# First attention of a decoder kernel: queries, keys and values projected with tokens as rows, rotated along the free axis and turned by TensorE

## The chip, the cores and the metric

The program runs on all 8 cores of one Trainium2 chip, one launch, two sequences per core and no exchange between cores. The metric is the device time of the slowest core, in microseconds (us), as a median over runs. A core has TensorE (PE, with its weight loads as PEld), VectorE (DVE), ScalarE (ACT), GpSimd (POOL) and SyncE (SP), which here only issues DMAs. TensorE's granted clock is shown as a share of 2.4 GHz: 1.00 is 2.4 GHz and 0.50 is 1.2 GHz. Cores 0 to 3 are one die, 4 to 7 the other.

## The reference, cut to what matters

Two decoder layers follow each other; the change lies in the first attention of the first layer alone. Cut to that:

```python
q = (x @ Wq).reshape(B, T, 16, 32)      # 16 heads of two halves q1, q2 of 16
k = (x @ Wk).reshape(B, T, 4, 32)       # 4 key heads, each used by 4 query heads
v = (x @ Wv).reshape(B, T, 4, 32)
q1, q2, k1, k2 = rope of each half      # pairs (2i, 2i+1): o1 = x1*c - x2*s, o2 = x1*s + x2*c
s1 = einsum('bhtd,bhsd->bhts', q1, k1) * scale + causal_mask ; s2 likewise
a1, a2 = softmax(s1), softmax(s2)
lam  = exp(sum(lq1*lk1)) - exp(sum(lq2*lk2)) + LAMBDA_INIT
diff = a1 - lam * a2
out  = group norm of einsum('bhts,bhsd->bhtd', diff, v) ; out @ Wo
x = layernorm(x + out) ; then a convolution layer, a mixture of experts, and the second layer
```

T is 128 tokens, D is 256, B is 2 per core.

## The kernel before, in words

Every engine has one queue of instructions, written out by hand; semaphores order them across engines. There is no scheduler: what stands in the block of an engine (from line 1889 on) is the order in which it runs.

**Projections** (`projections0`). One item is a batch entry b and a column group n: n = 0 are the keys, n = 1 to 4 the queries of head group n - 1. For each item `project` makes four matmuls (line 318) with the weights stationary and the 128 tokens moving: two for the 128 columns and two for their rotation partners, so the weight matrix holds each column twice (11 tiles of 128 columns with the values). The result has columns on partitions and tokens along the free axis. On DVE `rotate` multiplies 128x256 in PSUM with cosine and sine (line 254), `add` adds the halves (line 261), and `mask_keys` (line 266) writes the keys of b twice, each time with the other half zeroed. Items 0 to 2 run first; the others are spread over the units of the attention by the table `items`. The values of both b are projected in unit 6 (line 327) and copied in unit 6 (line 294).

**Attention units** (`heads0`). There are 8 units k, four per batch entry. In unit k, PE writes the causal bias (line 451, two matmuls of 512 columns, bf16) and four score matmuls (line 459) into one of two pairs of PSUM banks, `s_all`; the pair is written again two units later, when ACT has read it. DVE takes the negated row maxima (line 398), ACT makes 8 exponentials with sums (line 391), DVE the reciprocal and the factor (lines 418, 428), POOL multiplies 128x1024 (line 381), DVE adds pairs (`a_diff`, line 438), PE transposes `a_diff` three units later (line 471), and DVE or ACT copies that (line 402). In a unit DVE's order is: maximum of k, items, reciprocal and factor of k-1, sum of k-2.

**Around it.** DVE also makes the two sums of lambda (`dve_lambda`) ahead of unit 0 and the sign row (`dve_sign`, three instructions) in unit 0. POOL first makes four products of 128x1024 for the later convolution (`pool_pairs`, line 674), with the small `pool_rows` after the second; SP waits for `pool_rows` before it loads the 2 MB convolution matrix. After the last unit ACT's next instruction is the first copy of the convolution (line 694, `c_Y`); so its start is the end of the last unit's exponentials. All that follows waits in a chain on these units. `keep_clock` makes matmuls of ones for nothing but activity.

## Time and profile before

| | |
|---|---|
| median of 3 runs | 228.75 us (227.67 to 229.99) |
| the profiled execution's own time | 226.3 us |
| its span, slowest core (core 7) | 224.5 us |
| spans of the 8 cores | 216.1 to 224.5 us |
| PE busy over the span | 192.3 us (86%) |
| DVE busy | 171.9 us (77%) |
| ACT busy | 109.0 us (49%) |
| POOL busy | 122.6 us (55%) |
| PE in the chain that ended last | 47% |
| line 318 (projections), PE, 80 records | 13.0 us |
| line 459 (scores), PE, 64 records | 13.1 us |

A float32 matmul is two records in the trace. Timelines are read as: start, duration, engine, line, operation, out<-in with shapes, count; the bracket at the end tells how long the engine stood idle before, and what released it. The time that matters for a change in the first attention is not the busy sum, but when each core is through with the eight units, for the slowest core ends the run.

### The profile page before, as it was taken

To read this page: it belongs to the slowest core of one execution; us is meant where nothing else is said; L and a number is where in the kernel's file an instruction comes from. 1 tells how busy PE (TensorE), PEld (TensorE's weight loads), DVE (VectorE), ACT (ScalarE), POOL (GpSimd) and SP (SyncE) were. 2 spreads that over 40 slices of the span, in tenths; PEclk is the share of its full clock that TensorE was granted. 3 is DMA by queue.
4 is the path that set the end of the run, shared out by engine and by line. 5 is a ranking of instruction groups with operands and counts; after the bars stand their busy time and mean duration, and the time that the engine had idled before them with its cause. 6 is when DMAs were issued, how large, how long until landed. Compare 5 with 4: busy or idle time off the path is not lost.

```text
span 224.5 us, 4089 instructions; the slowest of 8 cores (216.1 to 224.5 us)
## 1 busy us (share of the span) xinstructions
PE 192.3 (86%) x1322; PEld 166.1 (74%) x1322; DVE 171.9 (77%) x401; ACT 109.0 (49%) x363; POOL 122.6 (55%) x130
## 2 busy tenths in 40 slices
PE   6776999989955999999798979999999998757871
PEld 6442765667845999999687969999999997644750
DVE  0597679985489549469667899798999977699874
ACT  2035659877622074065341775777776846132020
POOL 3285175766585619469533367657758752155221
PEclk9995599999996799999999999999999999999998
DMA  5786991000400059974995448978978000000001
GB/s 128 189 234 192 251 315 47 0 0 3 140 0 1 4 113 242 347 216 66 237 246 181 139 144 275 246 206 305 278 185 331 10 0 4 0 0 0 3 0 47
DMA packets 19845, 29.90 MB, mean 133 GB/s; under 512 B 3024, under 2 KB 9456, under 8 KB 19824
## 3 DMA queue, kind: packets, MB, share of 16 engines
q1 hardware_dynamic: 19824, 29.64, 45.7%
q8 instruction: 11, 0.18, 0.3%
q14 instruction: 10, 0.08, 0.1%
HBM read 29.34 MB, written 0.29 MB: 132 GB/s over the span
## 4 chain that ended last, share of the span: by engine, by line
PE 47%; DVE 21%; DMA 17%; issue 5%; POOL 5%; SPq 3%; ACT 1%; DVEq 0%; POOLq 0%
DMA a_wv_raw<-in_a_wv 15%; PE scores L85 12%; PE scores L459 4%; PE bank L1005 4%; PE bank L318 4%; PE bank L748 3%; PE scores L74 3%; PE bank L1395 2%; DMA p_w<-in_a_w 2%; DVE X L137 2%; POOL ln_rstd L165 2%; PE scores L451 2%; PE bank L471 1%; DVE ln_stats L117 1%; SPq L1113 1%
## 5 line engine op out<-in xcount | busy, mean ns | idle before, releaser
L391 ACT ACTIVATE a_probs<-scores,a_negmax 128x128 f32<-128x128 f32 x64 | 22.5, 381 | 9.5 <-DVE a_negmax L398 9.5
L381 POOL TENSOR_TENSOR a_scaled<-a_probs,a_factor 128x1024 f32<-128x1024 f32 x8 | 17.5, 2182 | 13.2 <-DVE a_factor L428 13.2
L848 POOL TENSOR_TENSOR m_w_lo<-m_w_raw,m_w_hi 128x1024 fp32r<-128x1024 f32 x8 | 19.9, 2490 | 8.3 <-ACT m_w_hi L840 7.8
L1160 POOL TENSOR_TENSOR a_w_lo<-a_w_full,a_w_hi 128x512 fp32r<-128x512 f32 x16 | 20.9, 1309 | 6.0 <-ACT a_w_hi L1150 6.0
L165 POOL TENSOR_TENSOR ln_rstd<-ln_var_eps,minus_half 128x1 f32<-128x1 f32 x12 | 6.9, 585 | 28.3 <-DVE ln_var_eps L125 28.2
L1232 POOL TENSOR_TENSOR a_normed<-a_probs,a_recip 128x256 f32<-128x256 f32 x16 | 11.4, 710 | 19.9 <-DVE a_recip L1293 19.8
L1253 ACT ACTIVATE a_probs<-scores,a_negmax 128x128 f32<-128x128 f32 x32 | 11.5, 365 | 16.7 <-DVE a_negmax L1282 16.7
L1135 DVE TENSOR_TENSOR a_w_full<-a_w_raw 128x512 f32<-128x512 f32 x16 | 17.3, 1080 | 2.8 <-DMA a_w_raw<-in_a_w 2.8
L1888 PE MATMUL scores<-ones 128*128 128x128 f32 x112 | 16.0, 292 | 1.1 <-DVE ones L2032 1.1
L1888 PEld LDWEIGHTS scores<-ones 128*128 128x128 f32 x112 | 15.0, 206 | 1.2 <-DVE ones L2032 1.1
L318 PEld LDWEIGHTS bank<-p_xT,p_w 128*128 128x128 f32 x80 | 11.2, 219 | 6.2 <-DMA p_w<-in_a_w 4.3
L318 PE MATMUL bank<-p_xT,p_w 128*128 128x128 f32 x80 | 13.0, 316 | 3.2 <-DMA p_w<-in_a_w 2.6
L85 PE MATMUL scores<-XTh,m_w_hi 128*128 128x256 f32 x64 | 13.6, 294 | 1.6 <-DVE m_hid L963 1.6
L177 ACT ACTIVATE XTh<-bank 128x256 fp32r<-128x256 f32 x6 | 2.3, 385 | 25.5 <-PE bank L171 25.2
L391 ACT ACTIVATION_READ_ACCUMULATOR a_probs<-scores,a_negmax 128x1 f32 x64 | 14.1, 221 | 0.0
L1168 POOL TENSOR_TENSOR a_wv_lo<-a_wv_full,a_wv_hi 128x256 fp32r<-128x256 f32 x16 | 14.0, 878 | 0.0
L85 PE MATMUL scores<-XTh,a_w_hi 128*128 128x256 f32 x64 | 14.0, 300 | 0.0
L459 PE MATMUL scores<-p_kz,p_Q 32*128 32x256 f32 x64 | 13.1, 479 | 0.4
L1192 DVE TENSOR_TENSOR a_o_lo<-a_o_full,a_o_hi 128x256 fp32r<-128x256 f32 x16 | 12.9, 807 | 0.0
L1140 DVE TENSOR_TENSOR a_wv_full<-a_wv_raw 128x256 f32<-128x256 f32 x16 | 11.1, 691 | 2.4 <-DMA a_wv_raw<-in_a_wv 2.4
L963 DVE TENSOR_TENSOR m_hid<-m_act_g,scores 128x256 f32<-128x256 f32 x16 | 6.2, 416 | 8.5 <-ACT m_act_g L889 8.4
L85 PE MATMUL scores<-XTh,a_w_lo 128*128 128x256 f32 x64 | 12.6, 278 | 0.0
(245 smaller groups left out, 624.0 us busy)
## 6 DMA issues: line engine op xcount, KB each, us to landing
a_w_raw<-in_a_w SPq DMA_DIRECT2D x16, 512.0 KB, 5.8
m_w_raw<-in_m_w SPq DMA_DIRECT2D x8, 512.0 KB, 9.8
a_wv_raw<-in_a_wv SPq DMA_DIRECT2D x8, 512.0 KB, 6.9
a_o_raw<-in_a_wo SPq DMA_DIRECT2D x16, 256.0 KB, 4.2
c_toep<-c_rows_dram SPq DMA_DIRECT2D x1, 2048.0 KB, 11.5
m_w_down<-in_m_down SPq DMA_DIRECT2D x8, 256.0 KB, 5.9
p_w<-in_a_w SPq DMA_DIRECT2D x5, 256.0 KB, 5.3
n_wo<-in_a_wo SPq DMA_DIRECT2D x1, 512.0 KB, 4.5
```

The source lines that it names most:

```text
L85: last = nc.tensor.matmul(out, weights[i](n), x[k](n), start=(i == k == n == 0), stop=(k == 1 and n == tiles - 1))
L318: last = nc.tensor.matmul(proj_ps[i % 2][:, half * T:(half + 1) * T], w[:, dt, c], xT[:, dt, tokens(b)], start=(dt == 0), stop=(dt == DT - 1))
L381: nc.gpsimd.tensor_tensor(scaled[:, u % 2, :, :], probs[:, u % 3, :, :], factor[:, u % 2, :].unsqueeze(2).broadcast_to([P, R, T]), ALU.mult)\
L391: nc.scalar.activation(probs[:, k % 3, r, :], s_all[k % 2][:, r * T:(r + 1) * T], ACT.Exp, bias=negmax[:, k % 2, r:r + 1], accum_out=sums[ ...
L459: nc.tensor.matmul(banks[h][:, i * 2 * T:(i + 1) * 2 * T], Q[c, b, j, :], kz[c, b, :, :].rearrange("p r s -> p (r s)"), start=False, stop= ...
L848: nc.gpsimd.tensor_tensor(w_lo[:, e % RING, :, :], w_raw[:, e % RAW, :, :], w_hi[:, e % RING, :, :].bitcast(F32), ALU.subtract).then_inc(w ...
L1135: nc.vector.tensor_tensor(w_full[:, h % 2, :, :], w_raw[:, h % RAW, :, 0, :], w_raw[:, h % RAW, :, 1, :], ALU.mult)\
L1160: nc.gpsimd.tensor_tensor(w_lo[:, h % RING, :, :], w_full[:, h % 2, :, :], w_hi[:, h % RING, :, :].bitcast(F32), ALU.subtract).then_inc(wl ...
L1168: nc.gpsimd.tensor_tensor(wv_lo[:, c % 2, dt, :], wv_full[:, dt, :], wv_hi[:, c % 2, dt, :].bitcast(F32), ALU.subtract).then_inc(wvlo_done, 1)
L1192: nc.vector.tensor_tensor(o_lo[:, h % RING, :], o_full[:, h % 2, :], o_hi[:, h % RING, :].bitcast(F32), ALU.subtract).then_inc(olo_done, 1)
L1253: nc.scalar.activation(probs[:, k % 2, b, :], scores_of(k)[:, b * T:(b + 1) * T], ACT.Exp, bias=negmax[:, k % 2, b:b + 1], accum_out=sums[ ...
L1888: nc.tensor.matmul(banks[2][:, 0:P], env["ones"][:, :], env["ones"][:, :], start=True, stop=True)
```

## The change

Tokens become the rows. `xT` is stationary and the weights move: per batch entry two matmuls of 512 columns (`project`: keys and queries 0 to 2) and two of 256 (`project_rest`: query 3 and values). The partner columns are gone from the weight matrix (6 tiles of 128 columns). On DVE, `rope` multiplies by sine into SBUF and by cosine in place in PSUM, then adds half against half along the free axis into `rows`; the keys' two halves go to two rows that were zeroed at the start (`dve_zero`). PE turns `rows` in two groups of three (`turn`), ACT copies them to `kq` (`act_copy`) and copies the values (`act_values`). All of batch entry 0 is done ahead of unit 0, all of entry 1 in units 0 to 2. The sign row is made on POOL after the first product, and the four products are reordered, the last going behind the fifth multiply of the units; the convolution waits for the products by halves. Rotation table, identity and lambdas are issued on ACT's DMA queue. The host lays out weights and `xT` in the order in which they are loaded.

```diff
 def projections0(nc, m, env, inp):
+    WIDE, REST = 4 * P, 2 * P
+    PARTS = {0: (0, 2 * P), 1: (2 * P, 4 * P), 2: (0, P)}
     def sync(sp):
-        load(sp, 0)
-        load_x(sp, 0)
-        load(sp, 1)
-        sp.dma_start(trig[:, :, :], inp["trig"]).then_inc(const_in, 16)
-        sp.dma_start(row_mask[:, :], inp["row_mask"]).then_inc(const_in, 16)
-        load(sp, 2)
-        load_x(sp, 1)
+        for b in range(B):
+            sp.dma_start(xT[:, :, tokens(b)], inp["xT"][b]).then_inc(x_in[b], 16)
+            if b == 0:
+                for dt in range(DT):
+                    sp.dma_start(w[:, dt, 0:WIDE], inp["a0_w"][dt]).then_inc(w_in[dt], 16)
+                sp.dma_start(w[:, :, WIDE:WIDE + REST], inp["a0_w_rest"]).then_inc(rest_in, 16)
+    def act_load(act):
+        act.dma_start(trig[:, :, :, :], inp["trig"]).then_inc(const_in, 16)
+        act.dma_start(ident[:, :], inp["ident"]).then_inc(env["ident_in"], 16)
+        act.dma_start(lam_in[:, :, :].rearrange("p a d -> p (a d)"), inp["lambdas"].partition_broadcast(P))\
+            .then_inc(lam_in_done, 16)
+    def rope(dve, b, i):
...
+        nc.vector.tensor_tensor(groups(swapped[:, 0:width], i), groups(source(i), i), table(1, i), ALU.mult)\
+            .then_inc(times_sin, 1)
+        dve.wait_ge(times_sin, n + 1)
+        nc.vector.tensor_tensor(groups(source(i), i), groups(source(i), i), table(0, i), ALU.mult)\
+            .then_inc(times_cos, 1)
+        dve.wait_ge(times_cos, n + 1)
...
+            for a in range(2):
+                for h in range(2):
...
+                    last = nc.vector.tensor_tensor(*heads, ALU.add)
+            last.then_inc(roped, 1)
...
+        for a in range(2):
+            last = nc.vector.tensor_tensor(halves_of(out, a), halves_of(source(i)[:, start:width], a),
+                                           halves_of(swapped[:, start:width], 1 - a), ALU.add)
+        last.then_inc(roped, 1)
-    def dve_sign(dve):
+    def pool_sign(pool):
...
+    def project(pe, b):
+        pe.wait_ge(x_in[b], 16)
+        if b:
+            pe.wait_ge(roped, ROPES * (b - 1) + ROPED[1])
+        for dt in range(DT):
+            pe.wait_ge(w_in[dt], 16)
+            last = nc.tensor.matmul(wide_ps[:, 0:WIDE], xT[:, dt, tokens(b)], w[:, dt, 0:WIDE],
+                                    start=(dt == 0), stop=(dt == DT - 1))
+        last.then_inc(projected, 1)
+    def turn(pe, b, part):
...
+        pe.wait_ge(roped, ROPES * b + (ROPED[0] if part == 0 else ROPED[2]))
...
+        for n in range(3):
+            last = nc.tensor.transpose(out[:, n * T:(n + 1) * T], rows[:, b, 3 * part + n, :], ident[:, :])
+        last.then_inc(turned, 1)
 the convolution's first matmuls
-            pe.wait_ge(paired, 2 * LB)
             pe.wait_ge(h0["exped"], (h0["units"] - 1) * h0["rows"])
+        if h % NP == 0:
+            pe.wait_ge(paired, LB * (h // NP + 1))
 GpSimd
-            for mb in range(LB):
-                for half in range(2):
-                    cv["pool_pairs"](pool, mb, half)
-                    if (mb, half) == (0, 1):
-                        cv["pool_rows"](pool)
+            cv["pool_pairs"](pool, 0, 0)
+            pr["pool_sign"](pool)
+            cv["pool_pairs"](pool, 1, 0)
+            cv["pool_rows"](pool)
+            cv["pool_pairs"](pool, 0, 1)
             o0["pool_gains"](pool)
             for k in range(h0["units"] + 1):
                 h0["pool"](pool, k)
+                if k == 5:
+                    cv["pool_pairs"](pool, 1, 1)
 ScalarE
-            pr["act"](act)
+            pr["act_load"](act)
+            pr["act_copy"](act, 0, 0)
+            pr["act_lambda"](act)
+            pr["act_copy"](act, 0, 1)
+            pr["act_values"](act, 0)
             for k in range(h0["units"]):
                 h0["act"](act, k)
+                if k in (1, 2):
+                    pr["act_copy"](act, 1, k - 1)
+                if k == 2:
+                    pr["act_values"](act, 1)
```

On TensorE, from the first projections on, there stood before (`p_w` are the weights, `scores<-causal` the bias, `scores<-p_kz,p_Q` the scores of a unit):

```order
L318 MATMUL bank<-p_xT,p_w 128x128 x12
L451 MATMUL scores<-causal,ident_b 128x512 x2
L459 MATMUL scores<-p_kz,p_Q 128x256 x4
L318 MATMUL bank<-p_xT,p_w 128x128 x4
L451 MATMUL scores<-causal,ident_b 128x512 x2
L459 MATMUL scores<-p_kz,p_Q 128x256 x4
L318 MATMUL bank<-p_xT,p_w 128x128 x4
L451 MATMUL scores<-causal,ident_b 128x512 x2
```

and now there stands at the same place of the changed kernel:

```order
L332 MATMUL bank<-p_w,p_xT 128x512 x2
L342 MATMUL bank<-p_w,p_xT 128x256 x2
L355 MATMUL bank<-ident,p_rows 128x128 x6
L482 MATMUL scores<-causal,ident_b 128x512 x2
L490 MATMUL scores<-p_kq 128x256 x4
L332 MATMUL bank<-p_w,p_xT 128x512 x2
L342 MATMUL bank<-p_w,p_xT 128x256 x2
L482 MATMUL scores<-causal,ident_b 128x512 x2
L490 MATMUL scores<-p_kq 128x256 x4
L355 MATMUL bank<-ident,p_rows 128x128 x3
L482 MATMUL scores<-causal,ident_b 128x512 x2
```

All six transposes of entry 0 now stand ahead of the first scores, and both projections of entry 1 stand between the scores of units 0 and 1.

On VectorE, from the first rotation to the second row maximum, before:

```order
L254 TENSOR_TENSOR p_rot<-bank,p_trig 128x256
L261 TENSOR_TENSOR p_Q<-p_rot 128x128
L279 TENSOR_TENSOR p_lam_prod<-p_lam_in 128x32
L281 TENSOR_REDUCE p_lam_sum<-p_lam_prod 128x2
L398 TENSOR_REDUCE a_negmax<-scores 128x8
L286 MEMSET sign 128x4
L287 TENSOR_TENSOR p_lam_dif<-p_lam_exp 128x1
L289 TENSOR_SCALAR sign<-p_lam_dif 128x4
L254 TENSOR_TENSOR p_rot<-bank,p_trig 128x256
L261 TENSOR_TENSOR p_Q<-p_rot 128x128
L398 TENSOR_REDUCE a_negmax<-scores 128x8
```

and now, from the second row maximum on, which is that of unit 1 (`p_swapped` is the product with the sine, `p_rows` the rotated rows):

```order
L430 TENSOR_REDUCE a_negmax<-scores 128x8
L269 TENSOR_TENSOR p_swapped<-bank,p_trig 128x256
L272 TENSOR_TENSOR bank<-bank,p_trig 128x256
L291 TENSOR_TENSOR p_rows<-bank,p_swapped 128x16x8 x2
L269 TENSOR_TENSOR p_swapped<-bank,p_trig 128x128
L272 TENSOR_TENSOR bank<-bank,p_trig 128x128
L291 TENSOR_TENSOR p_rows<-bank,p_swapped 128x8x8 x2
L450 RECIPROCAL a_recip<-a_sums 128x8
L460 TENSOR_TENSOR a_factor<-a_recip,sign 128x8
L430 TENSOR_REDUCE a_negmax<-scores 128x8
```

The three sign instructions have left VectorE, and two of the three rotation steps of entry 1 stand between the row maxima of units 1 and 2.

On GpSimd, after the two constants, the changed kernel has this row of instructions (before it was: two products, the rows, two products, gain and offset, eight multiplies):

```order
L705 TENSOR_TENSOR c_pairs<-c_C 128x8x128
L307 MEMSET sign 128x4
L308 TENSOR_TENSOR p_lam_dif<-p_lam_exp 128x1
L310 TENSOR_SCALAR sign<-p_lam_dif 128x4
L705 TENSOR_TENSOR c_pairs<-c_C 128x8x128
L690 TENSOR_TENSOR c_kernel_rows<-c_kernel_rows,c_d_rows 16x1
L705 TENSOR_TENSOR c_pairs<-c_C 128x8x128
L564 TENSOR_SCALAR n_gain<-n_gn_w 128x4
L565 TENSOR_SCALAR n_offset<-n_gn_b 128x4
L413 TENSOR_TENSOR a_scaled<-a_probs,a_factor 128x1024 x5
L705 TENSOR_TENSOR c_pairs<-c_C 128x8x128
L413 TENSOR_TENSOR a_scaled<-a_probs,a_factor 128x1024 x3
```

The last product moved from ahead of the units to between the fifth and the sixth multiply.

## Rows read from the trace of the kernel before

**Rows 1.** Spans and granted clocks of two cores.
```profile
core 1: 223.8 us, clock 0.936
core 7: 224.5 us, clock 0.958
```
**Rows 2.** Chain that ended last, core 7: start, us, what.
```profile
30.53 0.43 PE scores L451 x2
30.96 1.42 PE scores L459 x8
32.38 1.09 PE bank L318 x8
33.47 0.44 PE bank L471 x4
...
51.87 0.43 PE scores L688 x2
```
**Rows 3.** Timeline of ACT, core 7: unit 0, unit 4 (first, last), end of units, a copy.
```profile
14.87 0.37 ACT L391 ACTIVATE a_probs<-scores,a_negmax 128x128 f32<-128x128 f32 x1 [0.93 <-DVE a_negmax L398]
...
33.67 0.37 ACT L391 ACTIVATE a_probs<-scores,a_negmax 128x128 f32<-128x128 f32 x1 [0.47 <-DVE a_negmax L398]
...
36.34 0.24 ACT L391 ACTIVATION_READ_ACCUMULATOR a_probs<-scores,a_negmax 128x1 f32 x1
...
46.55 0.64 ACT L694 ACTIVATE c_Y<-scores 128x512 f32<-128x512 f32 x1
47.97 0.59 ACT L402 COPY a_diffT<-bank 128x512 f32<-128x512 f32 x1 [0.78 <-DVE a_diffT L402]
```
**Rows 4.** Timeline of ACT, core 5: unit 0 and end of units.
```profile
14.88 0.37 ACT L391 ACTIVATE a_probs<-scores,a_negmax 128x128 f32<-128x128 f32 x1 [0.93 <-DVE a_negmax L398]
...
41.24 0.64 ACT L694 ACTIVATE c_Y<-scores 128x512 f32<-128x512 f32 x1
```
**Rows 5.** Timeline of ACT, core 1: end of units.
```profile
43.81 0.64 ACT L694 ACTIVATE c_Y<-scores 128x512 f32<-128x512 f32 x1
```
**Rows 6.** Timeline of PE, core 7: second projection, scores of unit 2 at half clock.
```profile
6.46 1.16 PE L318 MATMUL bank<-p_xT,p_w 128*128 128x128 f32 x8 [0.71 <-DMA p_w<-in_a_w]
...
19.02 1.01 PE L451 MATMUL scores<-causal,ident_b 128*128 128x512 bf16 x2 [2.42 <-DVE p_Q L261]
19.96 2.53 PE L459 MATMUL scores<-p_kz,p_Q 32*128 32x256 f32 x8
```
**Rows 7.** Timeline of PE, core 1: second projection.
```profile
7.07 1.62 PE L318 MATMUL bank<-p_xT,p_w 128*128 128x128 f32 x8 [1.50 <-DMA p_w<-in_a_w]
```
**Rows 8.** Timeline of DVE, core 7.
```profile
8.65 0.29 DVE L261 TENSOR_TENSOR p_Q<-p_rot 128x128 f32<-128x128 f32 x1
9.72 0.42 DVE L254 TENSOR_TENSOR p_rot<-bank,p_trig 128x256 f32<-128x256 f32 x1 [0.78 <-PE bank L318]
...
11.59 1.89 DVE L279 TENSOR_TENSOR p_lam_prod<-p_lam_in 128x32 f32<-128x32 f32 x1
...
32.41 1.23 DVE L398 TENSOR_REDUCE a_negmax<-scores 128x8 f32<-128x1024 f32 x1 [0.58 <-PE scores L459]
...
34.95 0.68 DVE L438 TENSOR_TENSOR a_diff<-a_scaled 128x512 f32<-128x512 f32 x1
...
47.80 2.00 DVE L438 TENSOR_TENSOR a_diff<-a_scaled 128x512 f32<-128x512 f32 x1
```
**Rows 9.** Timeline of DVE, core 4: the same product of lambda.
```profile
14.07 0.18 DVE L279 TENSOR_TENSOR p_lam_prod<-p_lam_in 128x32 f32<-128x32 f32 x1
```
**Rows 10.** Timeline of POOL, core 7.
```profile
9.61 3.82 POOL L674 TENSOR_TENSOR c_pairs<-c_C 128x1024 f32<-128x1024 f32 x2 [6.99 <-DMA c_C<-in_c_ctx]
...
47.36 1.90 POOL L381 TENSOR_TENSOR a_scaled<-a_probs,a_factor 128x1024 f32<-128x1024 f32 x1 [0.50 <-DVE a_factor L428]
```
**Rows 11.** Stretches of 1 us, core 7: PE, PEld, DVE, ACT, POOL busy, PEclk, DMA.
```profile
18.00:19.00 1.00, 0.00 (x0) 0.01 (x1) 0.97 (x4) 0.00 (x0) 0.64 (x3) 0.50 0.08 2
...
27.00:28.00 1.00, 1.00 (x5) 0.49 (x4) 0.97 (x4) 0.00 (x0) 0.28 (x1) 0.50 1.01 366
```

More of the change, by code:

```diff
@@ L269, in dve_first, with source, table @@
[L269 to L275 removed]
+    def source(i):
+        ps = rest_ps if i == 2 else wide_ps
+        lo, hi = PARTS[i]
+        return ps[:, lo:hi]
+    def table(kind, i):
+        if i == 0:
+            return trig[:, kind, :, :].unsqueeze(2).broadcast_to([P, 2, 2 * KV0, DH0])
+        n = (PARTS[i][1] - PARTS[i][0]) // DH0
+        return trig[:, kind, 1:2, :].broadcast_to([P, n, DH0])
@@ L277, in dve_lambda, with dve_zero @@
+    def dve_zero(dve):
+        nc.vector.memset(rows[:, :, 0:2, :], 0.0).then_inc(zeroed, 1)
     def dve_lambda(dve):
@@ L322, in project_values @@
-    def project_values(pe):
-        pe.wait_ge(w_in[NW], 16)
-        pe.wait_ge(roped, ITEMS)
-        for b in range(B):
-            for dt in range(DT):
-                last = nc.tensor.matmul(v_ps[:, b * P:(b + 1) * P], xT[:, dt, tokens(b)], w[:, dt, columns(NW)],
-                                        start=(dt == 0), stop=(dt == DT - 1))
-        last.then_inc(v_projected, 1)
-    items = {0: [3], 1: [4], 2: [5, 6], 3: [7], 4: [8], 5: [9]}
-    return dict(sync=sync, sync_rest=sync_rest, act=act, rotate=rotate, add=add, mask_keys=mask_keys,
-                dve_first=dve_first, dve_lambda=dve_lambda, dve_sign=dve_sign, dve_values=dve_values,
-                pool_const=pool_const, project=project, project_values=project_values, items=items, early=EARLY,
-                kz_done=kz_done, added=added, v_done=v_done, lam=lam, rows=NW)
+        if b:
+            pe.wait_ge(roped, ROPES * (b - 1) + ROPED[1])
@@ L340, in heads0, with act_values @@
+    def act_values(act, b):
+        act.wait_ge(roped, ROPES * b + ROPED[2])
+        nc.scalar.copy(V[:, b, :], rest_ps[:, P:2 * P]).then_inc(v_done, 1)
+    return dict(sync=sync, act_load=act_load, act_lambda=act_lambda, act_copy=act_copy, act_values=act_values,
+                rope=rope, dve_zero=dve_zero, dve_lambda=dve_lambda, pool_sign=pool_sign, pool_const=pool_const,
+                project=project, project_rest=project_rest, turn=turn, copied=copied, v_done=v_done, lam=lam)
 def heads0(nc, m, env, p0):
-    ident, bank, V, sign, Q, kz = (env[n] for n in ("ident", "bank", "V", "sign", "Q", "kz"))
+    ident, bank, V, sign, kq = (env[n] for n in ("ident", "bank", "V", "sign", "kq"))
```

208 lines of the change are left out of this document (100 added, 108 removed).

## The prediction

> **What bounds the kernel now.** I read the spans of the cores first: they lie between 216.1 and 224.5 us, and the run ends with core 7, closely followed by core 1 [rows 1]. Then the chain of waits of core 7. From 28 us to 42 us it stays on TensorE alone and repeats four pieces, 0.43 for the bias, 1.42 for the scores, 1.09 for one projection, 0.44 for the transposes [rows 2]: 3.38 us for each attention unit, without a gap. So a unit with a projection in it is bound by TensorE. Third, ACT's timeline. The exponentials of a unit take 2.91 us (36.34 + 0.24 - 33.67), unit 0 starts at 14.87, and the eight units end at 46.55 [rows 3]: 31.7 us. Core 5, which kept the full clock, needs 26.4 (14.88 to 41.24) [rows 4]; core 1 ends them at 43.81 [rows 5]. The difference is mostly the clock of TensorE. After 2.42 us of idleness on core 7 the bias took 1.01 and the score matmuls 2.53 [rows 6], the granted clock was 0.50 and was still so at 27 us [rows 11]. What follows the units waits for them, so I take it to shift as a whole.
>
> **The opening of the new kernel.** Times on core 7, full clock. (a) `project` needs the third load. Before, the third transfer of the queue let PE go at 6.46 [rows 6], with the same 640 KB ahead; on core 1 at 7.07 [rows 7]. I take 6.4. The longer pieces may bring it forward and the ACT queue's loads may hold it, so 5.7 to 7.9 by estimate. (b) The second matmul of 512 columns: 256 columns cost 0.43 [rows 2], so 0.86, with the latency 1.0: result at 7.4. (c) `rope`: a multiply of 128x256 takes 0.42 [rows 8], 0.45 with the wait for its result; small adds lie below the 0.29 of a 128x128 add [rows 8]; I take 0.10 to 0.21 for their issue. Step 0 (two multiplies, six adds) 1.7, step 1 1.4, step 2 (128 wide) 1.0, together 4.1. (d) lambda 0.4. Rotated at 11.9. (e) Three transposes 0.33 (0.11 each [rows 2]), bias 0.43, scores 1.42, with latencies scores at 14.2. (f) Maximum and handover 1.26 (32.41 to 33.67 [rows 3, 8]). Unit 0 starts at X = 15.5, against 14.87 [rows 3]. The projection work saved on PE does not help here: the first scores now stand behind all rotation of entry 0, since `turn` of the second group stands ahead of them.
>
> Two things come on top. **Clock**: PE idles from about 9.5 (first turn) to 11.95, 2.4 us, as long as the idleness that cost core 7 its clock [rows 6, 11]. At 0.50 the 2.2 us of turn, bias and scores become 4.4 at most; I take +1.5, bounds 0 and 2.2. **The hold by GpSimd**: the product of lambda took 1.89 while a product of GpSimd ran, and 0.18 when none did [rows 8, 9]; a rotation multiply, which reads PSUM, took its 0.42 in the same stretch [rows 8, 10]. So the new adds, with one operand in PSUM, are free of it, but `dve_lambda` is ready near 9.1 and the first product starts when `c_C` lands, 9.61 before [rows 10], perhaps a little sooner since it is issued sooner. I take a third of the hold, +0.5, bounds 0 and 1.8.
>
> All our rows show GpSimd first and VectorE held until the instruction's end. The Trainium skill (SBUF — State Buffer, section "SBUF: two separate sides") says that the shared port pair goes whole to whichever of the two started first. By the row alone lambda would pay 1.8, by that rule nothing if it starts 0.1 us ahead; the sum would be 1.3 us higher or 0.5 lower.
>
> **From X on, full clock.** Scores of unit 0 end at X - 1.3.
> - Unit 1: PE first makes both projections of entry 1, 4 x 0.43 + 2 x 0.43 = 2.6, then 1.85 of bias and scores: exponentials at X + 4.4. ACT idles 1.5.
> - Unit 2: DVE has the maximum of 1 (1.15), rope steps 1 and 2 (2.4), reciprocal and factor 0.35, and only then the maximum of 2: X + 8.3.
> - Unit 3: the first multiply of GpSimd starts at X + 7.1 and takes 1.90 [rows 10]; the second is ready and follows at once; VectorE's sum of unit 0 is released by the end of the first, comes after the start of the second and is held, as at 47.80, where it took 2.00 for 0.68 [rows 8, 10]. Without that X + 12.0 (ACT's two copies, 0.8 by the 0.59 of a larger one [rows 3], stand ahead), with it X + 12.9.
> - Units 4 to 6: bound by ACT (2.85) or by the loop of two units over `s_all`: wait, bias half 0.25, scores 1.42, maximum 1.26, exponentials 2.91 give 6.0 per two. X + 15.8, 18.8, 21.6.
> - Unit 7: the last product is now between multiplies 5 and 6, 1.9 (two in 3.82 [rows 10]), and the factor of unit 5, an instruction with two SBUF operands, is held until it ends: maximum of 7 about 1.2 late. X + 25.9, end X + 28.7. Before, these products ran ahead of the units and cost sign and lambda.
>
> The steady beat falls from 3.38 to 3.0, 0.38 for each of some five units, 1.9; the first three units and the two holds take more. Against the 26.4 of core 5 this is +2.3. Costed at nothing: fewer bytes of weights (covered by what is loaded for later stages; loads are not waited for between 13 us and the units' end), `dve_zero` (while DVE waits for loads; uncovered 0.5), `pool_sign` (GpSimd waits for the first factor; uncovered 0.8), and the ACT copies of entry 0 (ahead of unit 0; uncovered 1.2).
>
> **Sum.** End of units 15.5 + 1.5 + 0.5 + 28.7 = 46.2 on core 7, where it was 46.55: -0.3. On core 1 the loads come 0.6 later: 46.8, where it was 43.81 [rows 5]: +3.0, span 226.8. Core 1 becomes the slowest, 2.3 over the 224.5 of now. The profiled execution took 226.3, so 228.6; the median of the runs is 228.75, so **231.0**. The likeliest case's own range is 229.5 to 233.
>
> **Rivals.**
> - *The clock holds and lambda is not held.* Core 5 is for it, whose units took 26.4 and never ran slow [rows 4]; against it stands an idleness as long as the one of [rows 6]. Then the end of units is 44.2 (core 1 44.8), slowest span 224.8: 229.0, no change.
> - *The clock stays at 0.50 long*, as the 9 us of core 7 [rows 11]. Then PE's work up to the scores of unit 1, 6.7, is at half speed, some 4.5 late in all, and with a full hold +1.3 more on the one core that ends the run: span 229 to 231, 234.5. Against it: it needs both on a core that is already late.
> - *Faster: the shorter beat wins.* Were the rope steps and the sums hidden (no hold in unit 3 or 7, and rotation steps of entry 1 short enough to fit between maxima), the units after the first would come every 3.0: end X + 4.4 + 6 x 3.0 + 2.9 = X + 25.3, with X = 15.5 40.8 on core 7 and 41.4 on core 1. Slowest span about 221.4: 225.7. For it: every projection has left the chain of [rows 2], and sign has left VectorE. Against it: maximum plus steps 1 and 2 plus factor is 3.9 on VectorE by its rows. It decides if less than 1 us of the 3.4 of starts, steps and holds remains.
> - *The change does nothing here* can't be: rotation, order and layout all change on the path.
>
> **Chances.** Forecast case 0.45, clock holds 0.24, long half clock 0.15, faster 0.16. About 1% is what a measurement of this kernel can tell from no change: 226.5 to 231.0. The forecast case lies across the upper bound, some 0.24 above it; with the long half clock 0.39 slower. Of the faster case 0.14 lies below 226.5. The rest, 0.47, is within. The range 226.5 to 234.5 leaves out most of the faster case and the tail above.
>
> **What would show each step.** ACT's first exponential near 15.5 at full clock and up to 17.5 with half clock; that of unit 1 4.4 later, VectorE's maximum of unit 2 behind eight rotation instructions; the sum of unit 0 at about 2.0 us instead of 0.68; the factor of unit 5 at 1 us or more beside a product; granted clock 0.50 from about 11 us; the beat of units 4 to 6 near 3.0. The prediction is wrong if the third load lands before 5.7, if the sum of unit 0 gets in ahead of the second multiply, or if what follows the units does not shift with them.

## The result, and the profile after

The changed kernel takes **241.25 us** (median of 4 runs, 239.38 to 242.51), the kernel before 228.21 in the runs beside it: a ratio of 1.063, 95% interval 1.055 to 1.072. Some executions of either kernel run in a slower state at a lower granted clock, so here and below a time is the median of all runs, while ratios and mean spans use the fast ones alone, and every profiled execution is a fast one but that of e12. The forecast was 231.0 with a range to 234.5, so the result is slower than anything in the range. The profiled execution took 240.34 us, with a span of 238.5.

The page of the changed kernel (busy time of PE, its granted clock in 40 slices of 6 us, and the chain by engine and line):

```profile
PE 202.3 (85%) x1262; PEld 167.1 (70%) x1262; DVE 165.2 (69%) x408; ACT 110.4 (46%) x369; POOL 123.1 (52%) x133
...
PEclk9655965558999679999985999999999999999998
...
PE 55%; DVE 20%; DMA 10%; POOL 6%; issue 5%; ACT 2%; SPq 1%; DVEq 0%; POOLq 0%
```

The first ten digits of PEclk are the opening and the attention units. Below, the spans; compare [rows 1].

```profile
core 4: 230.1 us, clock 0.915
...
core 7: 238.5 us, clock 0.881
```

ACT on core 7, the first exponential of units 0, 1, 2, then 4 to 7, and the first convolution copy, which marks the end of the units; compare [rows 3]:

```profile
20.44 0.37 ACT L423 ACTIVATE a_probs<-scores,a_negmax 128x128 f32<-128x128 f32 x1 [3.93 <-DVE a_negmax L430]
...
27.79 0.37 ACT L423 ACTIVATE a_probs<-scores,a_negmax 128x128 f32<-128x128 f32 x1 [4.45 <-DVE a_negmax L430]
...
31.68 0.37 ACT L423 ACTIVATE a_probs<-scores,a_negmax 128x128 f32<-128x128 f32 x1 [0.62 <-DVE a_negmax L430]
...
40.73 0.37 ACT L423 ACTIVATE a_probs<-scores,a_negmax 128x128 f32<-128x128 f32 x1 [2.81 <-DVE a_negmax L430]
...
45.09 0.37 ACT L423 ACTIVATE a_probs<-scores,a_negmax 128x128 f32<-128x128 f32 x1 [1.46 <-DVE a_negmax L430]
...
49.45 0.37 ACT L423 ACTIVATE a_probs<-scores,a_negmax 128x128 f32<-128x128 f32 x1 [1.46 <-DVE a_negmax L430]
...
53.81 0.37 ACT L423 ACTIVATE a_probs<-scores,a_negmax 128x128 f32<-128x128 f32 x1 [1.46 <-DVE a_negmax L430]
...
56.56 0.64 ACT L726 ACTIVATE c_Y<-scores 128x512 f32<-128x512 f32 x1
```

Unit 0 starts at 20.44, where 15.5 to 17.5 was foreseen; the last four units come every 4.36 us, where 3.0 was foreseen. The end is at 56.56 instead of 46.55. Over the eight cores it moved from 43.5 to 56.7 on average (the mean of the starts of that copy), 13.2 us, while the mean span grew by 15.7 in the two profiled executions (220.0 to 235.8). So most of the time is lost in this stage.

**The opening.** TensorE on core 7, up to the scores of unit 0; compare [rows 6]:

```profile
6.56 1.10 PE L332 MATMUL bank<-p_w,p_xT 128*128 128x512 f32 x2 [2.57 <-DMA p_w<-in_a_w]
8.32 2.07 PE L332 MATMUL bank<-p_w,p_xT 128*128 128x512 f32 x2 [0.66 <-DMA p_w<-in_a_w]
10.18 1.91 PE L342 MATMUL bank<-p_w,p_xT 128*128 128x256 f32 x4
12.25 0.88 PE L355 MATMUL bank<-ident,p_rows 128*128 128x128 f32 x3 [0.15 <-DVE p_rows L291]
14.92 0.90 PE L355 MATMUL bank<-ident,p_rows 128*128 128x128 f32 x3 [1.80 <-DVE p_rows L291]
15.62 1.06 PE L482 MATMUL scores<-causal,ident_b 128*128 128x512 bf16 x2
16.61 2.53 PE L490 MATMUL scores<-p_kq 32*128 32x256 f32 x8
```

The first half of the weights lets TensorE go at 6.56. The second half comes at 8.32, and by then a half takes 2.07 instead of 1.10: the clock is already at half on this core, before the idleness that the prediction blamed. Cores 2 and 5 show the same. On core 0 the second half came at 9.30 after 1.50 of idleness:

```profile
9.30 2.08 PE L332 MATMUL bank<-p_w,p_xT 128*128 128x512 f32 x2 [1.50 <-DMA p_w<-in_a_w]
```

The other cores differ. On cores 0, 1, 3, 4 and 6 the first projection has the length of the half clock from its start (3.75 for both halves on core 3), although the granted clock on record there is 1.00; what made it slow stays open. On cores 1, 3, 4 and 6 the first turn was fast again (0.52 to 0.68), and the clock fell in or right behind the standstill of 2.0 to 2.4 us that follows, which is the one that the prediction named. Core 1:

```profile
12.66 0.52 PE L355 MATMUL bank<-ident,p_rows 128*128 128x128 f32 x3 [0.53 <-DVE p_rows L291]
15.32 0.90 PE L355 MATMUL bank<-ident,p_rows 128*128 128x128 f32 x3 [2.15 <-DVE p_rows L291]
```

**The units.** TensorE on core 7 from the first turn of a unit's result on:

```profile
35.00 1.11 PE L502 MATMUL bank<-ident,a_diff 128*128 128x128 f32 x4 [1.54 <-ACT p_kq L360]
35.91 1.06 PE L482 MATMUL scores<-causal,ident_b 128*128 128x512 bf16 x2
36.90 2.53 PE L490 MATMUL scores<-p_kq 32*128 32x256 f32 x8
39.36 1.11 PE L502 MATMUL bank<-ident,a_diff 128*128 128x128 f32 x4
```

And stretches of core 7 (stretch, length, PE busy and instructions, granted clock, DMA share, GB/s):

```profile
12.00:16.00 4.00, 2.05 (x8) 0.50 0.11 16
...
24.00:28.00 4.00, 3.95 (x21) 0.92 0.84 237
28.00:31.00 3.00, 1.52 (x11) 1.00 1.01 251
31.00:34.00 3.00, 2.42 (x10) 0.57 0.95 331
...
38.00:42.00 4.00, 3.95 (x16) 0.50 0.00 0
```

TensorE is busy without a gap, with three pieces a unit where there were four in [rows 2], and yet it is slower than before: 4.36 against 3.38. Bias, scores and turn take 1.06, 2.53 and 1.11 with their latencies, which is their length at 1.2 GHz. The clock came back near 24 us, fell again after a standstill of 1.4 us at 29 to 30 us and stayed at 0.50 until near 55 us, when the first matmuls of the convolution were running. On all eight cores the matmuls of the second projection are slow, those of units 1 and 2 fast, and those of units 4 to 7 slow at a granted clock of 0.50 (for core 0 the record has 1.00 up to 32 us, but the lengths are the same). Ahead of unit 4 stands a wait that the prediction doesn't have: at 35.00 TensorE had waited 1.54 us for `p_kq`, ACT's copy of the second batch's queries (0.54 to 1.68 over the cores).

### The profile page after: what moved, and what is told of

It reads as the page before. It is cut to its first block, busy times and chain, and to the rows that moved or that the text cites. A ratio compares the mean times of both kernels' runs of the same rounds, so it can differ in the third digit from the quotient of the medians.

```text
span 238.5 us, 3973 instructions; the slowest of 8 cores (230.1 to 238.5 us)
## 1 busy us (share of the span) xinstructions
PE 202.3 (85%) x1262; PEld 167.1 (70%) x1262; DVE 165.2 (69%) x408; ACT 110.4 (46%) x369; POOL 123.1 (52%) x133
## 4 chain that ended last, share of the span: by engine, by line
PE 55%; DVE 20%; DMA 10%; POOL 6%; issue 5%; ACT 2%; SPq 1%; DVEq 0%; POOLq 0%
PE scores L85 14%; DMA a_wv_raw<-in_a_wv 7%; PE scores L490 6%; PE bank L1037 5%; PE scores L74 4%; PE bank L1427 3%; PE bank L502 3%; DMA p_w<-in_a_w 3%; PE bank L332 2%; DVE X L137 2%; POOL ln_rstd L165 2%; PE scores L482 2%; POOL m_w_lo L880 2%; PE scores L1398 2%; PE bank L1417 2%
## 5 line engine op out<-in xcount | busy, mean ns | idle before, releaser
L413 POOL TENSOR_TENSOR a_scaled<-a_probs,a_factor 128x1024 f32<-128x1024 f32 x8 | 17.6, 2201 | 22.0 <-DVE a_factor L460 21.9
L1264 POOL TENSOR_TENSOR a_normed<-a_probs,a_recip 128x256 f32<-128x256 f32 x16 | 11.4, 710 | 19.0 <-DVE a_recip L1325 18.9
L430 DVE TENSOR_REDUCE a_negmax<-scores 128x8 f32<-128x1024 f32 x8 | 9.8, 1224 | 15.7 <-PE scores L490 15.7
L490 PE MATMUL scores<-p_kq 32*128 32x256 f32 x64 | 17.5, 631 | 0.4
L85 PE MATMUL scores<-XTh,m_w_hi 128*128 128x256 f32 x64 | 14.3, 306 | 3.8 <-DVE m_hid L995 3.8
L490 PEld LDWEIGHTS scores<-p_kq 32*128 32x128 f32 x64 | 7.3, 268 | 10.9 <-PE scores L490 5.5
L1200 POOL TENSOR_TENSOR a_wv_lo<-a_wv_full,a_wv_hi 128x256 fp32r<-128x256 f32 x16 | 14.5, 906 | 0.0
L85 PEld LDWEIGHTS scores<-XTh,m_w_hi 128*128 128x128 f32 x64 | 10.5, 197 | 4.2 <-issue 4.0
L85 PE MATMUL scores<-XTl,m_w_hi 128*128 128x256 f32 x64 | 13.0, 286 | 0.0
L85 PE MATMUL scores<-XTh,m_w_lo 128*128 128x256 f32 x64 | 13.0, 286 | 0.0
## 6 DMA issues: line engine op xcount, KB each, us to landing
c_toep<-c_rows_dram SPq DMA_DIRECT2D x1, 2048.0 KB, 13.1
```

What stands on the lines that cost most here:

```text
L85: last = nc.tensor.matmul(out, weights[i](n), x[k](n), start=(i == k == n == 0), stop=(k == 1 and n == tiles - 1))
L413: nc.gpsimd.tensor_tensor(scaled[:, u % 2, :, :], probs[:, u % 3, :, :], factor[:, u % 2, :].unsqueeze(2).broadcast_to([P, R, T]), ALU.mult)\
L490: nc.tensor.matmul(banks[h][:, i * 2 * T:(i + 1) * 2 * T], kq[c, b, 2 + j, :], kq[c, b, 0:2, :].rearrange("p r s -> p (r s)"), start=False ...
L1200: nc.gpsimd.tensor_tensor(wv_lo[:, c % 2, dt, :], wv_full[:, dt, :], wv_hi[:, c % 2, dt, :].bitcast(F32), ALU.subtract).then_inc(wvlo_done, 1)
```

## The experiments

Theories. **A**: the half clock of TensorE carries most of the loss, in the units above all. **B**: the late start (loads, rotation on VectorE, order on TensorE) carries it. **C**: the wait for the copies. **D**: the loads of ACT's queue hold up the weights. The spans of the cores differ by up to 8 us within one execution (216.1 to 224.5 before), with the landing of the weights among other things, and the time is that of the slowest of eight; so the table also gives the mean span over all cores of the runs compared, which is steadier. Unit 0 and end of the units are means over the eight cores of one profiled execution. e1 to e4 ran on one chip and e5 to e12 on another; the kernel before, run beside them, has a mean span of 221.6 on the first and 222.5 to 222.7 on the second, so a difference of 1 us across the two groups is no finding.

| kernel | time, us | ratio to before | mean span | unit 0 | end of units |
|---|---|---|---|---|---|
| before | 227.8 to 229.7 | 1 | 221.6 to 222.7 | 15.5 | 43.5 |
| changed | 241.25 | 1.063 (1.055 to 1.072) | 235.5 | 21.0 | 56.7 |
| e1 short matmuls everywhere | 233.97 | 1.026 (1.015 to 1.037) | 226.0 | 19.2 | 47.6 |
| e2 in the opening only | 239.26 | 1.051 (1.039 to 1.063) | 232.3 | 20.0 | 54.0 |
| e3 in the units only | 233.59 | 1.028 (1.017 to 1.039) | 228.4 | 21.0 | 51.5 |
| e4 banks exchanged | 241.12 | 1.058 (1.047 to 1.069) | 235.2 | 21.3 | 55.6 |
| e5 scores first | 237.85 | 1.045 (1.030 to 1.060) | 231.3 | 18.2 | 52.8 |
| e6 = e1 + e4 + e5 | 228.94 | 1.011 (0.987 to 1.035) | 223.4 | 16.8 | 44.6 |
| e7 loads held back | 241.13 | 1.062 (1.050 to 1.073) | 235.7 | 19.5 | 54.7 |
| e8 before, short matmuls | 229.94 | 1.004 (0.998 to 1.011) | 223.2 | 15.7 | 44.9 |
| e9 = e6, pairs ahead | 229.07 | 1.002 (0.998 to 1.007) | 223.5 | 17.1 | 44.3 |
| e10 = e9, unit 1 ahead | 232.16 | 1.011 (1.005 to 1.017) | 224.9 | 16.8 | 45.4 |
| e11 = e6 without e4 | 232.94 | 1.018 (1.011 to 1.026) | 225.0 | 16.8 | 45.4 |
| e12 = e10, loads held back | 233.50 | 1.014 (1.006 to 1.022) | 226.0 | | |

### e1, e2, e3: keeping TensorE at work

e1 is the whole of this edit, e2 the part ahead of the dots (the opening), e3 the part behind them (the units). In `project` the 4 short matmuls go between the two halves; that part of the edit is not shown.

```diff
-            keep_clock(6)
-            pr["project"](pe, 0)
+            keep_clock(14)
+            pr["project"](pe, 0, lambda: keep_clock(4))
             pr["project_rest"](pe, 0)
+            keep_clock(3)
             pr["turn"](pe, 0, 0)
+            keep_clock(8)
             pr["turn"](pe, 0, 1)
...
+                if k == 2:
+                    keep_clock(5, 4)
                 if k in (1, 2):
                     pr["turn"](pe, 1, k - 1)
+                if k >= 3:
+                    keep_clock(6 if k == 3 else 2, 6)
                 h0["pe"](pe, k)
```

> The changed kernel with short matmuls on the constant ones, whose results nobody reads, wherever TensorE stands still in the opening (14 of 128x128 ahead of the first projection, 4 between its two halves, 3 and 8 ahead of the two turns of the first batch) and in the first attention's units (5 ahead of the second batch's last turn, 6 ahead of the first turn of a unit's result, 2 ahead of each later one). Nothing else is changed. Theory A (the half clock carries the loss: TensorE's four pieces of a unit take .85, 1.20, 1.26 and 1.04 us at a granted clock of 0.50 and make the beat of 4.36): the granted clock stays near 1.0 from the scores of the first unit on, the beat of units 4 to 7 comes down to 3.0 to 3.4 us, the end of the units from 56.6 to 45 to 48 us on the slowest core, and the time to 229 to 233 us. Theory B (the late weights and the chain over VectorE carry it): the end of the units stays above 54 us and the time within 2 us of 241.

> Only the short matmuls of the opening; the units as in the changed kernel. Theory A: the second half of the first projection, the bias and the first scores go at the full clock (first scores 1.5 instead of 2.5 us, the exponentials of the first unit start at 18 to 19 instead of 20.4 us), and 1.5 to 3 us come off the time; the half clock of units 4 to 7 stays, as TensorE still stands still ahead of the turns there. Theory B: under 1 us comes off.

> Only the short matmuls of the units; the opening as in the changed kernel. Theory A: the first exponentials stay at 20.4 us, the clock does not fall again near 32 us, the beat of units 4 to 7 is 3.0 to 3.4 instead of 4.36 us, and 5 to 8 us come off the time (233 to 236). Theory B: the beat is set by VectorE and ScalarE and stays over 4 us, the time within 2 us of 241.

e3 took 7.1 us off the mean span (235.5 to 228.4) and 7.7 off the time. Its TensorE on core 7, the same place as above, with the two short matmuls of each unit in line 1919 (they count as x4, as the two of 512 columns above also do):

```profile
34.31 0.66 PE L502 MATMUL bank<-ident,a_diff 128*128 128x128 f32 x4 [0.82 <-ACT p_kq L360]
34.80 0.59 PE L482 MATMUL scores<-causal,ident_b 128*128 128x512 bf16 x2
35.33 1.49 PE L490 MATMUL scores<-p_kq 32*128 32x256 f32 x8
36.74 0.71 PE L1919 MATMUL bank<-ones 128*128 128x128 f32 x4
37.29 0.60 PE L502 MATMUL bank<-ident,a_diff 128*128 128x128 f32 x4
```

and two stretches of it:

```profile
20.00:24.00 4.00, 4.00 (x8) 0.51 1.06 298
...
42.00:46.00 4.00, 3.90 (x26) 1.00 0.00 0
```

More work in the unit, and a beat of 2.98 (34.31 to 37.29) instead of 4.36: bias 0.59 for 1.06, scores 1.49 for 2.53, turn 0.60 for 1.11. The exponentials of units 4 to 7 come 2.93, 3.13 and 3.72 apart. Theory A holds for the units. What e3 does not separate is which of its short matmuls matter: 11 fill the standstills ahead of units 3 and 4, and two more go into each unit behind them, so whether the clock fell for the standstill or could not come back for the lighter units is not shown (e9 holds the clock with one a unit). e2 took 3.2 off the mean span, though the interval of its ratio (1.039 to 1.063) overlaps that of the changed kernel; the units still fell to half clock, as this stretch of its core 1 shows:

```profile
36.00:40.00 4.00, 3.96 (x14) 0.50 0.42 161
```

e1 took 9.5 off. With its clock full from start to end on six of eight cores (on cores 3 and 4 it fell once, between 10 and 22 us), the units last 28.4 us from unit 0's start to their end (47.6 - 19.2), about as long as the 28.0 before; the 3.7 us by which unit 0 is late is what remains. This is the share of theory B, less what the short matmuls themselves held up: on core 7 they kept the first projection until 7.10, where the changed kernel began it at 6.56. The time of e1 does not show its gain over e3: in three of its four runs one core ended 4.0 to 7.4 us behind the next (core 3 in the profiled one, where the weights came late).

### e4: the wait for the copies

```diff
-    kT_ps, qT_ps = bank[5], bank[4]
+    kT_ps, qT_ps = bank[4], bank[5]
...
-            if u == 0:
-                pe.wait_ge(p0["copied"], 2 * B)
+            if u < 2:
+                pe.wait_ge(p0["copied"], 2 * B - 1 + u)
```

> The banks of the key turns and the query turns are exchanged, so that the first turn of a unit's result waits for the copy of the keys of the second batch and the next one for that of the queries, where the changed kernel lets the first wait for both. Theory C (this wait of 1.54 us at 35 us, ahead of the scores of unit 4, is one of the missed terms): the wait goes, unit 4's exponentials start 1 to 1.5 us earlier than 40.7 us, and 1 to 2 us come off the time. Theory A: the beat of units 4 to 7 stays 4.36 at a granted clock of 0.50, so that no more than those 1 to 2 us can come off. Rival: the copy of the keys is no earlier than needed, and nothing changes within 0.5 us.

The wait is gone, and the turn starts behind the scores (core 7 of e4):

```profile
31.54 2.53 PE L490 MATMUL scores<-p_kq 32*128 32x256 f32 x8
34.01 1.11 PE L502 MATMUL bank<-ident,a_diff 128*128 128x128 f32 x4
34.91 1.06 PE L482 MATMUL scores<-causal,ident_b 128*128 128x512 bf16 x2
```

Unit 4 starts and the units end 1.1 us earlier, but the mean span moved by 0.3 only, and the time not at all. So the wait is real and what it is worth at the half clock stays open. What the exchange is worth at the full clock, e11 tells.

### e5: the scores of unit 0 ahead of the second turn

```diff
             pr["turn"](pe, 0, 0)
+            h0["pe_scores"](pe, 0)
             pr["turn"](pe, 0, 1)
             for k in range(h0["units"]):
-                h0["pe_scores"](pe, k)
+                if k:
+                    h0["pe_scores"](pe, k)
```

> The changed kernel with the scores of unit 0 ahead of the turn of the first batch's query rows on TensorE (they need only the first turn, which holds both key rows and the first query row). Theory B1 (the order on TensorE puts the scores behind the last part of the rotation on VectorE): the exponentials of unit 0 start at 17.5 to 18.5 us instead of 20.4 to 21.9, the end of the units falls from 56.7 by 1.5 to 2.5 us, and the mean span over cores from 235.7 to 233.5 to 234. Theory A (half clock): the beat of units 4 to 7 stays 4.36. Rival: unit 1 waits for the second projection at the half clock, so that an earlier unit 0 is given back at once and the end moves under 0.5 us.

Unit 0 starts 2.8 us earlier and the mean span is 4.2 shorter, more than expected. The end of the units moved by 3.9, where 1.5 to 2.5 was expected. The order on TensorE alone thus cost about 2.8 at the start (2.4 at the full clock, from 19.2 in e1 to 16.8 in e11): the scores need only the keys and the first query row, which are turned at 12.25, and stood behind the rotation of rows that they don't read.

### e6: together

e1, e4 and e5 together, with 4 short matmuls between the first turn and the scores and the five ahead of the second batch's turn in the other bank.

> All short matmuls of the opening and of the units, the exchanged banks, and the scores of unit 0 ahead of the second turn, together. With the short matmuls alone unit 0's exponentials started at 19.2 us (mean of the cores), the units ended at 47.6 us and the mean span was 226.0 us; the kernel before has 15.5, 43.5 and 221.9 us. Theory: the scores ahead bring 2 to 2.5 us and the banks up to 1 us, which now is no longer hidden by the beat at the half clock: exponentials from 16.7 us, end of the units at 44.5 to 45.5 us, mean span 222.5 to 224 us, time 228 to 231 us. Rival: VectorE, which rotates the second batch between the units, takes the gain back, and the end stays above 46.5 us and the time above 232 us.

228.94 us: of the 13 us in the mean span 0.7 is left (223.4 against 222.7 for the kernel before in the same runs). The interval of its ratio, 0.987 to 1.035, is wide; e9 has more runs. The predicted hold of VectorE by GpSimd now shows. VectorE, then GpSimd, on core 7 of e6:

```profile
38.02 1.34 DVE L462 TENSOR_TENSOR a_factor<-a_recip,sign 128x8 f32<-128x8 f32 x1
```

```profile
37.43 1.90 POOL L707 TENSOR_TENSOR c_pairs<-c_C 128x1024 f32<-128x1024 f32 x1
```

The factor of 8 columns takes 1.34 instead of 0.16 and ends with the product (37.43 + 1.90 = 39.33; 38.02 + 1.34 = 39.36). The Trainium skill (SBUF — State Buffer, section "SBUF: two separate sides") gives the shared ports whole to whichever starts first, and these rows agree. In the changed kernel itself the factor of unit 5 stood behind a copy on VectorE and came only as the product ended (48.12 + 1.90 = 50.02), so it took 0.16:

```profile
50.00 0.16 DVE L460 TENSOR_TENSOR a_factor<-a_recip,sign 128x8 f32<-128x8 f32 x1
```

```profile
48.12 1.90 POOL L705 TENSOR_TENSOR c_pairs<-c_C 128x1024 f32<-128x1024 f32 x1
```

### e7: the loads of ACT's queue held back

```diff
         act.dma_start(trig[:, :, :, :], inp["trig"]).then_inc(const_in, 16)
+        act.wait_ge(w_in[1], 16)
         act.dma_start(ident[:, :], inp["ident"]).then_inc(env["ident_in"], 16)
```

with `dve_lambda` behind the rotation and `pool_sign` behind the next product.

> The changed kernel with the identity and the lambdas issued only when the second half of the weights has landed (the product of the lambdas stands behind the three rotations on VectorE, and the sign behind one more group of pairs on GpSimd). Theory D (the loads of ScalarE's queue hold up the weights): the second half of the weights lands by 7.0 us instead of 7.4 to 9.3, the rotation starts by 9 us instead of 10.4 to 11.2, and up to 1.5 us come off. Rival: the weights come as before, since their own bytes and the first data set the time, and nothing changes within 0.5 us but the turn of the first rows, which waits for the identity (0 to 1 us lost).

In the profiled run the second half of the weights came without a wait on seven of eight cores and unit 0 started 1.5 us earlier, but the mean span is the same (235.7). The wait that the rival named is there too: on all eight cores the first turn waited for the identity, 1.35 to 3.64 us. Not settled: the profile speaks for theory D, the spans don't.

### e8: the kernel before, with short matmuls

```diff
             for k in range(h0["units"]):
+                if k == 1:
+                    keep_clock(16)
                 h0["pe_scores"](pe, k)
```

> Control: the kernel before with 16 short matmuls in the standstill of TensorE ahead of the scores of unit 1 (about 16 to 19 us), after which its granted clock is 0.50 until 28 us. Theory A2: there too the half clock costs something: the beat of units 1 to 3 comes down, the end of the units from 43.5 to 41 to 42.5 us, and 1 to 2 us come off. Rival: ScalarE's eight exponentials a unit (beat 3.37) set the end of the units, and the mean span stays within 0.7 us of 221.9.

Its clock stays full through the stretch that ran at half on core 7 of before [rows 11]:

```profile
18.00:22.00 4.00, 3.95 (x27) 1.00 0.08 4
```

and nothing is won: 1.004 (0.998 to 1.011). The 16 short matmuls took 3.74 us on core 7 and 5.23 at the half clock on core 2, and unit 1 started at 21.9 instead of 19.8 (mean of the cores), so what the full clock brought behind them was lost ahead of them. This speaks against the thought that e6 and e9 owe their time to something that the kernel before would gain too, but it is one place and one number of short matmuls; fewer of them, or some in the opening, were not run.

### e9 and e11: two terms priced at the full clock

e9 puts the last product of GpSimd ahead of the units and takes one short matmul out of each unit from the fourth on.

```diff
+            cv["pool_pairs"](pool, 1, 1)
             for k in range(h0["units"] + 1):
                 h0["pool"](pool, k)
-                if k == 5:
-                    cv["pool_pairs"](pool, 1, 1)
```

> The combination of the short matmuls, the exchanged banks and the scores ahead, and with it the last group of pairs on GpSimd before the units instead of between their products, and one short matmul less in each unit from the fourth on. In the combination that group (1.90 us) put off one product, and the step from unit 6 to unit 7 was 3.79 us instead of 2.9, and the step of TensorE with two short matmuls was 3.3 us. Theory: both come down to 2.8 to 2.9, the end of the units from 44.6 to 43 to 43.8 us, the mean span from 224.0 by 0.7 to 1.5 us. Rival: the clock falls again with one short matmul a unit, and the beat of units 4 to 7 goes back to 4.36.

From unit 0 to the end it took 27.2 us (44.3 - 17.1) against 27.8 in e6 and 28.0 before. The step from unit 6 to unit 7 fell from 3.79 to 3.27 and the one before it from 2.93 to 2.79, so the hold was worth about 0.5 and the short matmul 0.1; the mean span did not move, where 0.7 to 1.5 was expected. At 229.07, ratio 1.002 (0.998 to 1.007), it is with e6 the best version, and in time equal to the kernel before; its mean span is 1.0 longer (223.5 against 222.5 in the same runs).

> The combination of the short matmuls and the scores ahead, without the exchanged banks, to price the missed wait where the clock is full. Theory C: ahead of unit 4 TensorE waits again for the copy of the second batch's queries; the exponentials of unit 4 start 0.8 to 1.5 us later than with the exchange (31.6 us), and the mean span is 0.7 to 1.2 us longer than 224.0. Rival: the wait is covered by that for the exponentials of unit 2, and nothing changes within 0.5 us.

e11 is e6 with the old banks. The wait is back (core 7 of e11), unit 4 starts at 32.9 instead of 31.8, the units end 0.8 later, and the mean span is 1.5 longer (1.8 against the kernel before in the same runs, with only two runs of e11 in it):

```profile
28.72 0.66 PE L504 MATMUL bank<-ident,a_diff 128*128 128x128 f32 x4 [0.82 <-ACT p_kq L362]
```

So theory C's term is worth 0.8 to 1.8 us once the clock is full.

### e10 and e12: unit 1 ahead, and the loads again

e10 puts the scores of unit 1 ahead of the second projection, the second batch's rotation behind the maximum of unit 1 (its last part behind that of unit 2), both copies behind unit 2's exponentials, and the five short matmuls ahead of the second batch's turn go.

```diff
-                if k == 0:
+                if k == 1:
                     pr["project"](pe, 1)
                     pr["project_rest"](pe, 1)
...
-                if k in (1, 2):
-                    pr["turn"](pe, 1, k - 1)
+                if k in (2, 3):
+                    pr["turn"](pe, 1, k - 2)
```

> The one before it, and the scores of unit 1 ahead of the second projection on TensorE, with the second batch's rotation behind the maximum of unit 1 on VectorE (the last part of it behind that of unit 2) and both copies of the second batch behind unit 2's exponentials. Theory: unit 1's exponentials start 2 us earlier, unit 2's about 1 us, unit 4's up to 0.7 us, so that the end of the units comes down to 42.3 to 43.3 us and the mean span another 0.5 to 1 us. Rival: the copies of the second batch come later than the scores of unit 4 can bear, and the gain is gone at unit 4: no change within 0.5 us.

Unit 1 did start 1.7 us earlier, and unit 2 0.6 later than in e9. On four cores the clock fell between 16 and 24 us, and the projection ran at half speed; core 1 of e10:

```profile
16.00:20.00 4.00, 3.60 (x11) 0.64 0.43 131
20.00:24.00 4.00, 4.00 (x8) 0.51 0.91 180
```

On the others the maximum of unit 2 stood behind the rotation (at 23.65 on core 0, where the scores had been ready at 22.8). Neither expectation named that. The rival shows too: on core 0 TensorE waited 0.49 us for `p_kq` ahead of unit 4's scores, and the step from unit 3 to unit 4 was 3.5 us instead of 2.8.

> The kernel with everything, and the identity and the lambdas issued only when the second half of the weights has landed. With the half clock the weights came 1 us earlier by that and the first exponentials 1.4 us earlier in the profiled run, but the spans did not move. Theory D: at the full clock it shows: the first exponentials start by 15.8 us, the end of the units at 41.5 to 42.5 us, mean span 221 to 222 us, time 226 to 228 us (the kernel before: 223.1 and 228 to 229). Rival: the end of the units moves by under 0.5 us, since the turn of the first rows waits for the identity.

The cause that the rival named holds: the identity now comes last. The first turn on core 1 of e12:

```profile
14.12 0.55 PE L358 MATMUL bank<-ident,p_rows 128*128 128x128 f32 x3 [3.14 <-DMA ident<-in_ident]
```

It waited 3.14 us. Unit 0 started at 18.9 (mean of the cores) instead of 16.8 and the units ended 2.9 later, which neither expectation had, in an execution that may have been late for other reasons too. The ratios of e12 and e10 can't be told apart (1.006 to 1.022 and 1.005 to 1.017). So holding the loads back brought nothing here; that it costs something is likely and not shown.

## Why the prediction was wrong

The forecast case gave an end of the units of 46.2 us on core 7; it was 56.56. The 10.4 us come from these steps.

- **The third load** ("I take 6.4", bounds 5.7 to 7.9): 8.3 on core 7 and 9.3 on cores where it was latest, outside the bounds. +1.9.
- **The second half of the projection** (full clock, result at 7.4): 2.07 at half clock, result at 10.4. On core 7 the opening's half clock began with the wait for weights, not with the standstill behind the first turn (on four other cores it did begin there). +1.0. A row on record could have told: on core 1 of the kernel before the second projection took 1.62 behind a wait of 1.50 [rows 7] where core 7 took 1.16, and the third was wholly at half length:

```profile
9.94 2.08 PE L318 MATMUL bank<-p_xT,p_w 128*128 128x128 f32 x8 [1.25 <-DMA p_w<-in_a_w]
```

The prediction read [rows 7] only as a later load. Its 0.43 for 256 columns is no reading of [rows 2], where four float32 matmuls of 256 take 1.42; but the first half took 1.10 at the full clock for the 1.0 of the sum, so nothing hangs on it.
- **The rotation** (4.1, and 0.4 for lambda): 10.43 to 14.87, 4.44. Right. Adds with one operand in PSUM ran beside GpSimd's product without a hold, as foreseen (four in 0.49 from 11.36 on, the product from 10.09 to 12.00). The hold of lambda (+0.5) did not happen on core 7 (0.18), where lambda came as the product ended; in e1, where it came earlier on most cores, the same instruction took 0.18 to 1.35, on average 0.5 over its own 0.18.
- **Turn, bias, scores** (2.3, and +1.5 for the clock): 4.2 us from 14.92 on; the +1.5 was a little short. Unit 0 at 20.44 instead of 17.5.
- **From X on**: unit 1 at X + 7.35 (4.4 foreseen), since the two projections ran at half clock too, 3.78 and 1.91. Unit 2, 3.9 later: right. Unit 3, 3.3 later instead of 4.6: the hold of the sum was foreseen at 2.0, but it took 0.69, since the factor of unit 1 stood ahead of it and waited in its place. The second multiply needed that factor, so the sum got in ahead of it, which is one of the things that the prediction said would show it wrong. VectorE on core 7 of the changed kernel:

```profile
31.79 0.72 DVE L460 TENSOR_TENSOR a_factor<-a_recip,sign 128x8 f32<-128x8 f32 x1
32.52 0.69 DVE L470 TENSOR_TENSOR a_diff<-a_scaled 128x512 f32<-128x512 f32 x1
```

- **Unit 4** (2.9 after unit 3): 5.8. Of it 1.54 was the wait for the copy of the queries, which I left out although the change writes it: `pe` waits for all four copies ahead of the first turn of a result, as the banks are shared. The rest is half clock.
- **Units 5 to 7** ("the steady beat falls from 3.38 to 3.0"): 4.36 each. This is the step that failed most, with the same assumption of a full clock in unit 1 and unit 4: +3.0 here (13.1 for the three, where 10.1 was foreseen with the hold in unit 7, which did not happen), +3.0 in unit 1 and about +1.3 in unit 4. The work was counted rightly, and e3 shows 2.98 for it at the full clock; but the clock was assumed full once the units ran, because it was so in [rows 4] and in the chain of [rows 2]. The rival with a long half clock had it end with the scores of unit 1, as the 9 us of [rows 11], and missed that it comes a second time. The projections that left the units had been part of the work beside which bias and scores took 0.43 and 1.42 [rows 2].
- **At the full clock** the sum from X to the end nearly holds: 28.4 in e1 for 28.7. In part that is luck: unit 3 was 1.3 shorter and unit 7 0.6 shorter than foreseen, and unit 4 1.0 longer by the wait that was left out. The rival in which the clock holds (229.0) does not come out even so: e1 takes 233.97, because unit 0 starts at 19.2 and not at 15.5.
- **What follows shifts as a whole**: true within 2.5 us. Mean span less end of the units is 176.5 in the profiled run before and 179.0 after, and 177.3, 177.9 and 179.0 in e1, e6 and e9. What makes up the 2.5 us of the changed kernel behind the units stays open.

On the shares, from the mean spans, with 13 to 14 us lost in all: keeping the clock in the opening and units brings back 9.5 (235.5 to 226.0). Against the kernel before in the same runs e1 is then 4.4 longer, e11 2.5 and e6 0.7, so the scores first bring 1.9 and the exchanged banks 1.8; by the end of the units they bring 2.2 and 0.8 (47.6, 45.4, 44.6). The rest, about 1 us, would be the load and the rotation ahead of unit 0; no run shows it by itself, and in the times of e6 and e9 it lies within what the comparison can tell.

## What to carry to other kernels

A kernel with less work on TensorE can run slower on TensorE: ask of each stretch that becomes lighter whether the granted clock will hold there, and read what happens after each standstill in the opening too, not only at the place known from before. Where a new wait guards a shared bank, follow it as one follows a load: name what is late behind it. And place the first consumer right behind the part of the producer that it reads; here a single line of order was worth 2 to 3 us at the start of the chain.

## What the runs showed of the hardware

- TensorE, busy without a gap as the profile counts it, can stay at 1.2 GHz: on every core it was busy more than 11.6 of the 12 us from 38 to 50 us at a granted clock of 0.50, and the clock came back only with the convolution. The Trainium skill (TensorE: Matmul & The Clock Gate, section "What's actually happening") says that the default state is throttled and that activity releases it; these rows differ, and the measurement decides: it stayed throttled while it was busy. With the short matmuls of e1 and e3 the same units ran at 1.00.
- The granted clock on record can miss a slow stretch: on core 0 of the changed kernel it is 1.00 up to 32 us, while two float32 matmuls of 512 columns took 3.78 at 20.46 us, as on core 7 at 0.50 (1.98 in e10 at 1.00). The length of a known instruction is the check.
- The fall can differ between cores that do the same: in e10 core 1 stood still for 0.32 us ahead of its second turn and 0.57 ahead of unit 1's scores, and had a granted clock of 0.64 from 16 to 20 us; core 4 stood still for 0.66 and 0.57 at the same places and kept 1.00.
- GpSimd's product held a factor of 8 columns for 1.2 us (e6), ending with it.
